# Attention operands through DRAM: the next part's store ahead of this part's loads, and load rows of 4 KB

### What does this kernel compute?

```python
q = (query @ Wq.T + bq).reshape(B, S, 16, 8).transpose(0, 2, 1, 3)
k = (key @ Wk.T + bk).reshape(B, S, 16, 8).transpose(0, 2, 1, 3)
v = (value @ Wv.T + bv).reshape(B, S, 16, 8).transpose(0, 2, 1, 3)
attn = jnp.einsum('bhqd,bhkd->bhqk', q, k)          # layers 1 to 3 scale it
attn = jnp.where(mask, attn, NEG)                   # layers 0 and 2 only
attn = jax.nn.softmax(attn, axis=-1)
x = x + jnp.einsum('bhqk,bhkd->bhqd', attn, v).transpose(0, 2, 1, 3).reshape(B, S, 128) @ Wo.T + bo
```

### What does the change do?

`thirds_sync` is split in two. SyncE issues the store of part n first and then the loads of part n-1, in both stages. The loads of the third part (queries of group 0) go from the block of `project` to the beginning of the block of `attend`. The DRAM table has a new shape: for each group and piece, channel m of a stack, the four stacks j, and the tokens. The host orders the channels of the query and key weights, of their biases and of the rope table as `by_dims`, so that partition 4m + j holds channel m of stack j, and a load reads one row of 4 KB per partition where it read four of 1 KB. The store still writes rows of 1 KB, three per partition.

```diff
-def thirds_sync(nc, c, s, sp, n, turned_jobs=None):
+def thirds_store(nc, c, s, sp, n):
     side, g = s.jobs[n]
-    table = c.thirds[side][:, :, g * GN:(g + 1) * GN]
     sp.wait_ge(s.made, s.OPS * (n + 1))
-    sp.dma_start(table, s.pieces[:, n % 2]).then_inc(s.stored[n % 2], 16)
+    sp.dma_start(c.thirds[side][g].rearrange("s m j n -> (m j) s n"), s.pieces[:, n % 2]).then_inc(s.stored[n % 2], 16)
+
+def thirds_load(nc, c, s, sp, n, turned_jobs=None):
+    side, g = s.jobs[n]
     sp.wait_ge(s.stored[n % 2], 16 * (n // 2 + 1))
     if g >= s.RING:
         sp.wait_ge(turned_jobs, 4 * GT * (g - s.RING + 1))
-    spread = table.rearrange("(j m) s n -> m j s n", j=4)
     for half in range(2):
         for k in range(4):
-            sp.dma_start(s.rings[side][k::4, g % s.RING, half], spread[:, :, s.SLOTS[side][half][k], :]
+            sp.dma_start(s.rings[side][k::4, g % s.RING, half], c.thirds[side][g, s.SLOTS[side][half][k]]
                          ).then_inc(s.landed[side][g % s.RING], 16)
...
             for n in range(thirds.EARLY):
-                thirds_sync(nc, c, thirds, sp, n)
+                thirds_store(nc, c, thirds, sp, n)
+                if n:
+                    thirds_load(nc, c, thirds, sp, n - 1)
...
+            thirds_load(nc, c, thirds, sp, thirds.EARLY - 1)
             for n in range(thirds.EARLY, len(thirds.jobs)):
-                thirds_sync(nc, c, thirds, sp, n, st_psum)
+                thirds_store(nc, c, thirds, sp, n)
+                if n > thirds.EARLY:
+                    thirds_load(nc, c, thirds, sp, n - 1, st_psum)
+            thirds_load(nc, c, thirds, sp, len(thirds.jobs) - 1, st_psum)
...
-        c.thirds = [nc.dram_tensor(f"thirds{side}", [P, 3, T], BF16, kind="Internal").ap() for side in range(2)]
+        c.thirds = [nc.dram_tensor(f"thirds{side}", [NG, 3, 32, 4, GN], BF16, kind="Internal").ap() for side in range(2)]
...
+    by_dims = np.arange(P).reshape(4, 32).T.reshape(P)
-    f["wa"] = np.ascontiguousarray(np.stack([np.stack([at(n, "Wq").T, at(n, "Wk").T, at(n, "Wv").T[:, by_rows],
+    f["wa"] = np.ascontiguousarray(np.stack([np.stack([at(n, "Wq").T[:, by_dims], at(n, "Wk").T[:, by_dims], at(n, "Wv").T[:, by_rows],
```

More of the change, by code:

```diff
@@ L2061, in host_arrays @@
     by_rows = np.arange(P).reshape(4, 4, HD).transpose(1, 0, 2).reshape(P)
-    f["wa"] = np.ascontiguousarray(np.stack([np.stack([at(n, "Wq").T, at(n, "Wk").T, at(n, "Wv").T[:, by_rows],
+    by_dims = np.arange(P).reshape(4, 32).T.reshape(P)
+    f["wa"] = np.ascontiguousarray(np.stack([np.stack([at(n, "Wq").T[:, by_dims], at(n, "Wk").T[:, by_dims], at(n, "Wv").T[:, by_rows],
                                                        at(n, "Wo").T[by_rows]]) for n in range(4)]).transpose(2, 0, 1, 3))
     swap = np.arange(P).reshape(H, 2, HD // 2)[:, ::-1].reshape(P)
-    f["wrot"] = np.ascontiguousarray(np.stack([at(3, k).T[:, swap] for k in ("Wq", "Wk")], 1))
-    f["bcol"] = np.ascontiguousarray(np.stack([at(n, k) for n in range(4) for k in ("bq", "bk")]
-                                              + [at(3, k)[swap] for k in ("bq", "bk")]
+    f["wrot"] = np.ascontiguousarray(np.stack([at(3, k).T[:, swap[by_dims]] for k in ("Wq", "Wk")], 1))
+    f["bcol"] = np.ascontiguousarray(np.stack([at(n, k)[by_dims] for n in range(4) for k in ("bq", "bk")]
+                                              + [at(3, k)[swap[by_dims]] for k in ("bq", "bk")]
                                               + [at(n, "bv")[by_rows] for n in range(4)], 1))
@@ L2072, in host_arrays @@
     sign = np.where(np.arange(P) % HD < HD // 2, -1.0, 1.0)[:, None]
-    f["rope"] = np.ascontiguousarray(np.stack([cos, sin * sign], 1).astype(np.float32))
+    f["rope"] = np.ascontiguousarray(np.stack([cos, sin * sign], 1)[by_dims].astype(np.float32))
     f["ident"] = np.eye(P, dtype=np.float32)
```

### Where does the old version spend its time?

The page is one execution under the profiler, slowest core; times in us unless marked ns, Lnnn a source line. Parts: engine busy times, 40 slices in busy tenths (PEclk is TensorE's granted clock), DMA queues, the critical chain, the costliest instruction groups (busy, mean ns, idle before and its releaser), DMA issues. The chain is left out here.

```text
span 1427.1 us, 45496 instructions
## 1 busy us (share of the span) xinstructions
PE 1079.0 (76%) x17751; PEld 824.1 (58%) x17759; DVE 878.1 (62%) x2194; ACT 662.8 (46%) x1633; POOL 546.5 (38%) x997
## 2 busy tenths in 40 slices
PE   6698888999597788699906999965788885576640
PEld 4477766665376677389903777743466665354430
DVE  5577765556576775643364666747776765893335
ACT  4366664222365665256602555543465566352210
POOL 2456411000475520252263555201465410177860
PEclk9699998999778889899956999987798895795555
DMA  7455502900455523023215454210445513503337
GB/s 226 145 166 152 151 22 82 285 1 1 128 155 152 152 73 135 19 90 83 78 42 162 137 154 140 60 61 22 152 142 153 160 33 102 179 28 57 51 41 294
DMA packets 169888, 159.31 MB, mean 112 GB/s; under 512 B 19728, under 2 KB 163152, under 8 KB 168912
## 3 DMA queue, kind: packets, MB, share of 16 engines
q1 hardware_dynamic: 161488, 146.98, 33.5%
q0 software_dynamic: 8192, 9.45, 3.5%
HBM read 106.76 MB, written 49.59 MB: 110 GB/s over the span
## 5 line engine op out<-in xcount | busy, mean ns | idle before, releaser
L607 DVE TENSOR_REDUCE a_m<-psum 128x4 f32<-128x512 f32 x512 | 329.1, 685 | 191.6 <-PE psum L490 85.9
L649 ACT ACTIVATE a_pt<-psum 128x512 f32<-128x512 f32 x512 | 294.0, 600 | 211.8 <-PE psum L538 209.2
L497 PE MATMUL psum<-t_q,t_k 32*128 32x128 bf16 x4096 | 182.2, 227 | 8.4 <-issue 4.4
L490 PE MATMUL psum<-t_k,t_q 32*128 32x128 bf16 x2048 | 120.0, 233 | 80.4 <-DMA t_q<-thirds 72.0
L497 PEld LDWEIGHTS psum<-t_q,t_k 32*128 32x128 bf16 x4096 | 129.5, 98 | 55.9 <-issue 34.7
L547 PE MATMUL psum<-a_pt,v_x 128*32 128x128 f32 x4096 | 154.7, 294 | 3.4 <-issue 2.4
L490 PEld LDWEIGHTS psum<-t_k,t_q 32*128 32x128 bf16 x2048 | 77.2, 95 | 91.7 <-DMA t_q<-thirds 76.7
L547 PEld LDWEIGHTS psum<-a_pt,v_x 128*32 128x32 f32 x4096 | 114.2, 117 | 21.3 <-issue 7.3
L694 POOL CAST max_parts<-a_m 128x16 bf16<-128x16 f32 x128 | 25.4, 198 | 233.5 <-DVE a_m L607 233.2
L538 PE MATMUL psum<-a_mt,minus_sb 32*128 32x128 bf16 x2048 | 111.7, 226 | 1.7 <-issue 1.7
L538 PEld LDWEIGHTS psum<-a_mt,minus_sb 32*128 32x128 bf16 x2048 | 82.9, 100 | 15.4 <-issue 2.5
(11 more groups left out here) (282 smaller groups left out, 2546.9 us busy)
## 6 DMA issues: line engine op xcount, KB each, us to landing
t_k<-thirds SPq DMA_DIRECT2D x256, 128.0 KB, 2.7
t_q<-thirds SPq DMA_DIRECT2D x256, 128.0 KB, 2.8
thirds<-gates SPq DMA_DIRECT2D x64, 384.0 KB, 3.3
sum_rows<-zero_row SPq DMA_DIRECT2D x1, 8448.0 KB, 31.0
end_sums<-sum_rows SPq DMA_DIRECT2D x16, 512.0 KB, 10.0
w_up<-in_f_up SPq DMA_DIRECT2D x1, 4096.0 KB, 16.8
slots_x<-zero_row SPq DMA_DIRECT2D x2, 1536.0 KB, 9.1
e_xb<-slots_x SPq DMA_DIRECT2D x48, 64.0 KB, 1.9
```

The lines of the kernel that those rows point to most:

```text
L490: return nc.tensor.matmul(score_bank[job % 3][:, j * P:(j + 1) * P], queries[r, g % 3, 0, j, within(t)], keys[r, g % 3, 0, j, within(t)], ...
L497: nc.tensor.matmul(turned_bank[job % 3][:, j * P:(j + 1) * P], keys[r, g % 3, half, j, within(t)], queries[r, g % 3, half, j, within(t)], ...
L607: nc.vector.reduce_max(m[:, t % 2, 4 * r:4 * r + 4], score_bank[job % 3].rearrange("p (h k) -> p h k", h=4), AX).then_inc(maxed, 1)
L649: nc.scalar.activation(pt[:, t % 2, 4 * r:4 * r + 4, :].rearrange("p h q -> p (h q)"), turned_bank[job % 3], ACT.Exp, scale=scale).then_in ...
```

### How long did it take before?

| what | before |
|---|---|
| time, median of 3 runs (lowest, highest) | 1435.0 us (1433.13, 1447.94) |
| profiled execution: its own time, its span | 1428.85 us, 1427.1 us |
| busy: PE, DVE, ACT, POOL | 76%, 62%, 46%, 38% |
| idle of PE ahead of L490 (score matmuls) | 80.4 us, of it 72.0 until the loads of t_q |
| SPq L289 waiting for the store to land | 175.5 us in 64 times |
| POOL L263 waiting for a store | 38.8 us in 15 times |
| loads of t_k and of t_q, issue to landing | 256 and 256, 128 KB each, median 2.7 and 2.8 us |
| stores (thirds), issue to landing | 64, 384 KB each, median 3.3 us |
| issue of one load, min / median | 577 / 605 ns |
| granted clock, stretch 55 to 200 us (attention of layer 0) | 0.93 |
| granted clock, 387 to 546 us (layer 1) | 0.83 |
| granted clock, 797 to 961 us (layer 2) | 0.97 |
| granted clock, 1018 to 1163 us (layer 3) | 0.82 |

### Did it help?

Change in run time: -3.9%.

The kernel takes 1385.7 us in the median (four runs, 1372.75 to 1396.46) where before took 1435.0 (four runs, 1433.13 to 1447.94): a ratio of 0.961, 95% interval 0.951 to 0.971. One of the four runs, the slowest, is left out of the ratio as disturbed. The two profiled executions are 40.0 us apart: 1428.85 and 1388.87 us, spans 1427.1 and 1387.1 us.

A forecast was written before the change was run, and what follows sets the result against it. The prediction took SyncE's chain of transfers to bound the attention of layers 1 and 3. 40 us less there and 7 more at layer 3's start gave 33 less, 1402, kept at 1404 us for contention, range 1390 to 1425.

The forecast's parts named there:

- the bound that the change removes: Attention of layers 1 and 3: the store's landing, median 3.3 us, is taken out of SyncE's chain of transfers.
- What bounds the stretch: Attention of layers 1 and 3: SyncE's chain sets 19.4 us a group; TensorE waits for queries 30.7 and 24.1 us.
- a new loop: Attention of layers 1 and 3: loads follow the next part's store, which GpSimd makes two tiles later; 16.0 us a group.
- the length of the new loop: Attention of layers 1 and 3: 7.5 us to GpSimd's last operation, 0.6 store, 5.0 issues, 2.8 landing: 16.0 us.
- about 3.3 us come back in each of six groups, in two layers: 40 us less: Attention of layers 1 and 3: gain from the store's landing leaving SyncE's chain, 40 us in all.
- The term that was put too long: New loop's first term: a group's first score to GpSimd's last operation on the part to be stored, 7.5 us.
- near what the engines need without the wait: Attention of layers 1 and 3: the new loop's 16.0 us a group is close to the engines' own need.
- Layers 0 and 2 gain nothing: Attention of layers 0 and 2: their work needs 18 to 20 us a group, so no gain.
- The start of layer 3, 7 us more: Layer 3: third part's loads wait for the projection's end; first scores at 1026.8 and not 1020.16, 7 us more.
- The start of layers 0 to 2 unchanged: Layers 0 to 2: the third part's loads, moved behind the projection's end, start at the same time as before.
- The sum: Whole kernel: 40 us less and 7 more give 33 less, 1402 us; 1404 kept for some contention.
- The strongest way to the other side: Loads tied to the later store land as late as before, none of 40 us returns, layer 3 starts late: 1442 us.

### Why was the prediction right in its way and wrong in its size?

The direction and the bound that the change removes were right. The main cause of the measured outcome is the order of the store and the loads in SyncE's queue: with the order alone changed and the old rows kept, the kernel took 1391.6 us beside 1431.9 for before, which is 40.3 us of the 45.5 that the whole change brought when it was timed beside them. SyncE's loads had waited 175.5 us for stores to land in before, and with the order changed no such wait is left. With the rows alone changed the kernel took 1420.3, 11.7 us less; the two sum to 52 us, which the intervals do not tell apart from 45.5.

Point by point:

**What bounds the stretch.** The forecast took SyncE's chain (store, landing, eight loads, twice a group) as the bound in the attention of layers 1 and 3, 19.4 us a group, and expected about 16.0 from a new loop over GpSimd's next part, its store and the loads behind it. The new loop is there. With GpSimd's parts made one tile earlier, the waits within the attention went away and the kernel took 1370.1 us, 16 less.

**The step that failed: the length of the new loop, and with it "about 3.3 us come back in each of six groups, in two layers: 40 us less".** In the profiled executions these two attentions became 21.9 and 23.1 us shorter, 45.0 in all. The forecast built the loop from 7.5 us (a group's first scores to GpSimd's finished part), 0.6 for the store, 5.0 to the last load's issue and 2.8 to its landing, which add up to 15.9 and were put at 16.0. Measured from first scores to first scores, a group took 15.6 us in layer 1 and 15.4 in layer 3, where before took 19.5 and 19.3: 3.9 us less a group and not 3.3.

The term that was put too long is the first. Its 7.5 us had been read off in before, behind a wait of 1.48 us, where TensorE ran at a granted clock of 0.57. In the changed kernel, in a group of layer 1 with the clock at 1.00 (first scores at 444.03), the same way took 6.2 us, the store and the loads 9.0 (for a forecast of 8.4), and the whole loop, up to the next group's first scores, 15.2. In the next group (459.26), with the clock at 0.55, the two took 7.7 and 9.7 us, and the loop 17.4. The forecast said nothing of the clock.

The forecast also called 16.0 us near what the engines need without the wait, so its 40 us amount to closing nearly all of TensorE's waits within the two attentions, 20.8 and 20.0 us. They did not all close. They fell by 14.2 us in layer 1 and by 12.6 in layer 3, 26.8 together, and 6.6 and 7.4 us stayed. With the waits gone altogether, in the kernel with GpSimd's parts one tile earlier, the query loads of successive groups started 14.3 us apart in layer 1. What the forecast put at nothing is that TensorE's busy time fell too, with the same matmuls: from 130.2 to 123.0 us and from 127.5 to 121.0, 13.7 together, at a granted clock of 0.89 and 0.90 for 0.83 and 0.84. Waits and busy time together are 40.5 of the 45.0 us. That 40 and 45 lie so near each other is in part luck: less of the waits closed than the forecast needed, and the busy time made up for it.

**Layers 0 and 2 gain nothing.** From the first store to the end of the attention, layer 0 took 4.2 us less (185.3 to 181.1) and layer 2 3.5 us more (207.5 to 211.0). Their sum is near nothing, but neither is. The attention of layer 2 took 181.0 us in the one trace of before and 184.0 to 185.3 in all seven others, 185.3 with only the order changed and 184.0 with only the rows. So it came with either part of the change alone, and the one trace of before may itself be the odd one. The cause was not tried and stays open.

**The start of layer 3, 7 us more.** The profiled executions show 6.0 us, and with these loads put back into the projection's block the first scores came 7 us earlier. **The start of layers 0 to 2 unchanged:** right in layers 0 and 2 within 0.3 us; in layer 1 the first scores came 2.0 us earlier.

**The sum.** Attention of layers 1 and 3 -45.0, start of layer 3 +6.0, start of layer 1 -2.0, layer 0 -4.2, layer 2 +3.5, the rest about +2: 40 us, the distance of the two profiled executions, where the forecast had 33 and then kept 2 back. The medians differ by 49 us, and by 45.5 when both kernels were timed again. The remaining 9 (or 6) us lie in how single executions scatter. Before ran from 1423.4 to 1447.9 us over all its timed runs, and the point forecast was set from the median 1435.0, 6 us above the execution that the rows came from. So of the 18 us between 1404 and 1385.7, about 9 come from the terms of the sum (40 us less where the point forecast had 31) and about 9 from the executions that were timed. The changed kernel scatters as well, and its two traces differ in which group starts fall on the side of the lower clock. With GpSimd's parts one tile earlier, where no such wait is left, the four runs lay within 2.1 us. That the clock makes the scatter is not shown: with twelve more matmuls in front of each wait, where every start within the two attentions kept 1.00 in the trace, the four runs still lay 10.9 us apart.

**The strongest way to the other side**, that the loads tied to the later store land as late as before and nothing comes back, did not occur: what was left of it is 6.6 and 7.4 us of waits in layers 1 and 3.

### What carries over to other kernels?

When one queue stores and reloads data in turn, put the next store ahead of this part's loads, so that the queue never stands still for a landing. Here that was worth 40.3 of 1431.9 us. Then look for the loop that the new order closes, here over GpSimd, which makes the next part: with each part made one tile earlier the kernel took another 16 us less. When a wait ahead of TensorE closes, read the granted clock of the work behind the wait as well: here the way from a group's first scores to GpSimd's finished part took 7.5 us at a granted clock of 0.57 and 6.2 at 1.00, and the forecast had used the 7.5.

### What did the runs show that was not expected?

A wait of only 1.41 us ahead of a group was followed by a granted clock of 0.55 over the next 3.7 us, and one of 1.10 us by 1.00. Of the group starts within the attention of layers 1 and 3 in all traces, those behind waits of 0.20 to 1.25 us ran at 1.00, and those behind 1.41 us and more at 0.50 to 0.69. The exception is the kernel with twelve more matmuls in front of the wait, which kept 1.00 behind waits of 1.42 and 1.48 us too.

Where SyncE had been idle, the issue of a store took 0.54 us in before and with only the order changed, and 0.37 us in the changed kernel and with only the table and its rows changed; right behind loads it took about 0.6 us in all of them. So the store into the new table, whose rows are as short as before, was cheaper to issue where the queue had been idle. Why it was is not shown.
